# Trading the places of the queries' product and the small background instruction in odd steps of a recurrent cell

## What was changed

In odd steps the product with the queries goes from behind the second outer product to behind the first delta, and what the two background slots hold goes, both together, to where the product was. In every step the product is that of the state two steps back, where it was of the state one step back. The last tile has two products left over in place of one. In the tables of TensorE's slots, the first part of each half tile's sums comes one step later.

```diff
-SECOND_HALF_SUMS, FIRST_HALF_SUMS = (2, 6, 10, 14, 18, 22), (66, 70, 74, 78, 82, 86)
+SECOND_HALF_SUMS, FIRST_HALF_SUMS = (4, 6, 10, 14, 18, 22), (68, 70, 74, 78, 82, 86)
...
                 if there(j - 1) and not there(j):
+                    times_q(j - 1, STEPS - 2)
                     times_q(j - 1, STEPS - 1)
                     last_row_sums(j - 1)
                 for t in range(STEPS):
-                    before = (j, t - 1) if t else (j - 1, STEPS - 1)
+                    before = (j, t - 2) if t > 1 else (j - 1, STEPS - 2 + t)
+                    odd = t % 2 == 1
                     if there(j):
                         delta(j, t, 0)
-                    background(k, 2 * t)
+                    if not odd:
+                        background(k, 2 * t)
+                    elif there(j) and there(before[0]):
+                        times_q(*before)
                     if there(j):
                         outer(j, t, 0)
                         delta(j, t, 1)
                         add(j, t, 0)
-                    background(k, 2 * t + 1)
+                    if not odd:
+                        background(k, 2 * t + 1)
                     if there(j):
                         outer(j, t, 1)
-                        if there(before[0]):
-                            times_q(*before)
+                    if odd:
+                        background(k, 2 * t)
+                        background(k, 2 * t + 1)
+                    elif there(j) and there(before[0]):
+                        times_q(*before)
+                    if there(j):
                         add(j, t, 1)
```

## What the kernel has to compute

```python
x = x + 0.5 * ffn(layernorm(x))          # 64 experts of 128 -> 64 -> 128, top 8, and a shared one
x = x + cell(layernorm(x))
x = x + 0.5 * ffn(layernorm(x))

def step(S, inp):                        # 8 sequences of 256 rows in the inner function's names;
    k, v, q, beta = inp                  # here 2 sequences of 1024 rows, 8 heads, S is 32 x 32 each
    kn = k / (norm(k) + 1e-06)
    delta = v - einsum('bhij,bhj->bhi', S, kn)
    S = tanh(beta[..., None] * S + delta[..., None] * kn[..., None, :])
    Sq = einsum('bhij,bhj->bhi', S, q)
    return S, Sq * silu(Sq)
```

## The kernel as it stood

| | before |
|---|---|
| median of 3 runs | 1649.57 us |
| profiled execution, its own time | 1647.74 us |
| its span | 1646.0 us |
| VectorE (DVE) busy | 1551.8 us, 94% |
| ScalarE (ACT) busy | 1517.2 us, 92% |
| TensorE (PE) busy | 1168.8 us, 71% |
| chain that ended last | DVE 67%, issue 13%, ACT 6%, PE 5%, DMA 4% |

### One profiled run, no edit

The page is one execution under the profiler, slowest core; times in us unless marked ns, Lnnn a source line. Parts: engine busy times, 40 slices in busy tenths (PEclk is TensorE's granted clock), DMA queues, the critical chain, the costliest instruction groups (busy, mean ns, idle before and its releaser), DMA issues.

```text
span 1646.0 us, 39322 instructions
## 1 busy us (share of the span) xinstructions
PE 1168.8 (71%) x7100; PEld 1015.3 (62%) x7100; DVE 1551.8 (94%) x14494; ACT 1517.2 (92%) x7119; POOL 50.3 (3%) x59
## 2 busy tenths in 40 slices
PE   6476677776667777667777766777766777767686
PEld 6365566665556666556666655666655666666576
DVE  4599999999999999999999999999999999999993
ACT  3599999999999999999999999999999999999992
POOL 0000000000000000000000000000000000000000
PEclk9687699999999999999999999999999999996797
DMA  5734518081450907246090633709054270815400
GB/s 128 151 65 98 120 36 183 5 176 41 97 122 21 199 5 159 58 87 132 10 209 6 142 74 69 151 7 196 22 124 94 53 167 3 191 27 120 99 3 3
DMA packets 78827, 150.27 MB, mean 91 GB/s; under 512 B 53040, under 2 KB 62192, under 8 KB 62192
## 3 DMA queue, kind: packets, MB, share of 16 engines
q1 hardware_dynamic: 78576, 147.77, 42.2%
HBM read 142.41 MB, written 5.31 MB: 90 GB/s over the span
## 4 chain that ended last, share of the span: by engine, by line
DVE 67%; issue 13%; ACT 6%; PE 5%; DMA 4%; SPq 4%; POOL 0%; POOLq 0%; DVEq 0%; ACTq 0%
DVE PR L808 16%; DVE UU L820 14%; DVE WT L814 13%; DVE HG L756 8%; DVE PQ L828 7%; DVE DEL L808 5%; DMA QB<-query_rows 3%; SPq L295 2%; ACT QS L566 2%; ACT SR L573 2%; ACT qs_ps L566 1%; SPq L306 1%; PE acc_ps L401 1%; PE up L385 1%; PE up L386 1%
## 5 line engine op out<-in xcount | busy, mean ns | idle before, releaser
L385 PE MATMUL up<-XT,WU 128*128 128x256 f32 (+1 forms) x1152 | 366.9, 402 | 407.4 <-DVE HG L756 401.9
L808 DVE CUSTOM_DVE_ANT_0 PR<-SR,KB 128x33 f32<-128x33 f32 x4096 | 612.7, 186 | 17.8 <-ACT KB L556 7.3
L566 ACT ACTIVATE qs_ps<-SR,BN 128x32 f32<-128x32 f32 x2048 | 575.6, 281 | 9.8
L573 ACT ACTIVATE SR<-UU 128x64 f32<-128x64 f32 x2048 | 515.3, 252 | 39.2 <-DVE UU L820 20.9
L566 ACT ACTIVATE QS<-SR,BN 128x32 f32<-128x32 f32 x2048 | 532.4, 308 | 0.0
L385 PEld LDWEIGHTS up<-XT,WU 128*128 128x128 f32 x1152 | 183.1, 200 | 482.7 <-DVE HG L756 475.6
L814 DVE TENSOR_TENSOR WT<-KB,DEL 128x64 f32<-128x64 f32 x2048 | 439.4, 215 | 8.5 <-issue 0.2
L828 DVE TENSOR_TENSOR PQ<-SR,QB 128x128 f32<-128x128 f32 x1024 | 381.1, 372 | 4.6 <-DMA QB<-query_rows 4.2
L401 PE MATMUL acc_ps<-WD,HG 128*128 128x128 f32 x2048 | 341.8, 283 | 10.0 <-DVE HG L756 8.7
L401 PEld LDWEIGHTS acc_ps<-WD,HG 128*128 128x128 f32 x2048 | 319.0, 198 | 38.4 <-DVE HG L756 16.5
L808 DVE DVE_READ_ACCUMULATOR2_ANT DEL<- 128x1 f32 x4096 | 328.7, 80 | 0.6 <-issue 0.2
(11 more groups left out here) (95 smaller groups left out, 528.6 us busy)
## 6 DMA issues: line engine op xcount, KB each, us to landing
KB<-key_rows SPq DMA_DIRECT2D x256, 264.0 KB, 14.3
QB<-query_rows SPq DMA_DIRECT2D x256, 256.0 KB, 17.5
key_rows<-KT SPq DMA_DIRECT2D x64, 33.0 KB, 2.5
WU<-in_w_up SPq DMA_DIRECT2D x4, 512.0 KB, 6.8
WD<-in_w_down SPq DMA_DIRECT2D x4, 512.0 KB, 7.5
query_rows<-QT SPq DMA_DIRECT2D x64, 32.0 KB, 2.0
XA<-in_x SPq DMA_DIRECT2D x32, 32.0 KB, 2.1
out_y<-OT SPq DMA_DIRECT2D x32, 32.0 KB, 1.9
```

The source lines that it names most:

```text
L385: pe.matmul(to[:, cols], WU[:, e, :, :], XT[p % 2][:, both, :], start=True, stop=True)
L566: ins = act.activation(QS[h][:, hh, :], SR[:, (t - 1) % RING, g, 0:N], ACT.Identity, scale=beta[:, hh, h, t:t + 1])
L573: act.activation(SR[:, t % RING, g_of(h), 0:N], UU[:, g_of(h), :], ACT.Tanh).then_inc(s_done, 1)
L808: ins = dve.tensor_tensor_reduce(PR[:, g, :], SR[:, (t - 1) % RING, g, :], KB[:, t, g, :], 1.0, 0.0, ALU.mult, ALU.add, DEL[:, g:g + 1])
```

## On the chip

Slower: a run takes 2.1% more time than it did.

The kernel became slower: 1685.56 us (median of four runs, 1681.7 to 1685.88) against 1650.32 us for the kernel before (median of four runs), a ratio of 1.0211 with a 95% interval of 1.0194 to 1.0228. That is 35 us more, outside the forecast range of 1643 to 1668.

A forecast was written before the change was run, and what follows sets the result against it. VectorE (94% busy) and ScalarE (92%) pass half-states back and forth, so an odd step costs what VectorE issues plus what it waits for. Terms: 11 - 3 - 3 = +5 us, giving 1655 us, range 1643 to 1668.

The forecast's parts named there:

- With a small instruction present both holes stay filled, and the sum is even: In the 17 of a tile's 32 odd steps that hold a small instruction, the reordering neither gains nor loses time.
- The empty odd steps: Odd steps without a small instruction: lose 0.10 us, gain 0.06; about 0.045 us more in 15 steps of 16 tiles, 11 us.
- The wait for the query rows: The queries' product, taken a step later, waits little for its DRAM rows: of 4.2 us, an estimated 3 us back.
- More room for ScalarE: The later delta 1 of odd steps gives its tanh 0.10 us more room: an estimated 3 us back.
- The strongest way to the other side: ScalarE waits behind even steps are wider than shown; room worth 0.05 us in some 17 steps per tile (14 us): 1646 us.

## Afterwards

### Why the prediction was wrong

**The main cause.** The change moved small background instructions of odd steps some 0.85 us later in their step. In steps 45, 47, 51 and 53 of a tile these instructions prepare the next tile's cell inputs, in part through other engines, and the first instruction that uses GpSimd's answer, in the even step 52, kept its place. The sum of squares of the keys came 1.09 us into step 51 in place of 0.23; GpSimd then needs 1.66 us for the root, which had been ready 0.20 us ahead of its use; VectorE now stood still for 0.59 us in most tiles, with the recurrence behind it. The centred rows came 1.05 us into step 47 in place of 0.22, TensorE's transpose and ScalarE's copy of it were late, and with them a tanh that VectorE waits for. Of the 35 us lost, the trade made in the five odd steps 45 to 53 alone accounts for 21.5: the kernel took 1676.4 us with it, and 1654.9 us with no places traded but the two other parts of the change kept (the product taken one step later, and the first part of each half tile's sums one step later). Of these 21.5 us the traces show 16.8 in steps 47 to 54 of the inner tiles; another 2.7 lie in step 6, in tiles where TensorE had its lower clock. Traded in all other odd steps of the inner tiles, and not in these, it took 1659.7 us. With the cell inputs' instructions alone put back to their old places, the whole change took 1670.0 us.

**"With a small instruction present both holes stay filled, and the sum is even."** This is the step that failed. It counted what VectorE issues and left out who waits for the instruction's result. The first half held: steps 25 and 29, which hold a small instruction that no other engine waits for, take 1.39 us before and after. The conclusion did not: steps 48, 52 and 53, in which answers that such instructions ask of other engines are awaited or used, grew by 16 us in 14 tiles. The profile before gave the means to see it: GpSimd's root takes 1.66 us a time, the slot tables put its use three slots behind its source, and a step is about 1.5 us. The rule in the Trainium skill, "Perfetto Trace Analysis", section "Optimization Strategy", is to find what a gap on the busy engine waits for and to make that dependency start sooner or finish faster. The traces agree: the change made these dependencies start 0.8 to 0.9 us later, and the gap followed.

**The empty odd steps, about 11 us.** Odd steps without a small instruction were to lose 0.10 us, as the first half's addition comes later, and to gain 0.06 us on the way to the next delta. The mechanism was right and the size was not. Forecast were 0.045 us in each of 15 steps; the typical one, eight of the 15, went from 1.31 us to 1.33 us, 0.02 us. In one such step (tile 8, step 5) the way from the first addition to the next delta shrank from 0.60 us to 0.54, as forecast; the mis-sized term is the delay of the first addition, 0.08 us (0.71 us into the step before, 0.79 after) where 0.10 was forecast. A small error in one of two near numbers took half of their difference. Over the kernel with no places traded, all empty odd steps of the 14 inner tiles together grew by 1.5 us. Traded in the 27 other odd steps of the inner tiles, the places cost 4.8 us by the median, but in the trace of that run only 1.7 us of growth lie in empty odd steps, and 3.5 us in step 6.

**The wait for the query rows, 3 us back.** The product with the queries was to wait less for its rows from DRAM. Right in kind and size: 4.2 us fell to 0.8.

**More room for ScalarE, 3 us back.** The later second delta of odd steps was to give its tanh more room. Not seen. The median of 29 of the 32 even steps stayed the same to 0.01 us (all but 8, 48 and 52, which grew), and VectorE's wait for a tanh ahead of its delta rose from 6.1 us to 19.9.

**Lag and sums.** The prediction gave them no cost. With them alone the kernel took 1654.9 us, 4.4 us more than before. The first two parts of each half tile's sums now stand in neighbouring steps, and ScalarE waited 7.6 us for TensorE's `up` products where it had waited 1.1; step 8, where 2.7 us of these waits stand, went from a median of 1.53 us to 1.76. The sums were not put back alone, so how much is theirs and how much the lag's stays open.

**The first and the last tile.** The prediction left them out. They have gate products in odd steps too, and the change moves them later in the step, though the next silu of that ring of two buffers hangs on them. These tiles grew by 7.2 us; in the last one ScalarE waited 4.3 us, seven times, for an `up` product. The trade of places as a whole cost 30.7 us (1685.6 less 1654.9); if its parts add up, the other runs leave 4.4 us of it (30.7 less 21.5 and 4.8). That it is these tiles is read from the traces and was not run alone.

**The strongest way to the other side,** that room for ScalarE outweighs all and the kernel gets to 1646 us, did not come about; the change was forecast to be slower, and it was seven times as much slower as forecast (35 us against 5).

### What to carry to other kernels

When an instruction is moved on a busy engine, list first who waits for its result and how long the way back is; if it returns through another engine, its use has to move by as much as its source. An idle cost of zero in the profile before says only that the answer came in time, not by how much: here the slack was 0.20 us and the move 0.86. Where two instructions in a row depend on each other, one independent instruction between them uses time that would be lost. A second one in the same place gains nothing there, and leaves another such hole open.

### What the runs showed of the hardware

In these traces two VectorE instructions in a row cost less if the second doesn't need the first. A 128x64 outer product of 0.21 to 0.22 us lets an independent successor start 0.14 us after its own start (599.01 to 599.15), and one that waits for it 0.25 us (602.23 to 602.48) or 0.26 us (858.49 to 858.75) after it. An odd step has two places where an instruction needs the one just before it (two holes): between the first delta and its outer product, and between the second outer product and its addition. Two instructions can fill them, the product with the queries and the small background instruction. With both in one hole, whichever one it was, the 13 odd steps with a small instruction outside steps 47 to 54 grew by 0.13 us (product moved alone) and 0.10 us (background moved alone), and the kernel took 1694.4 and 1698.1 us: each half of the change alone is worse than both together.

The Trainium skill, "VectorE: DVE Perf Modes", section "The DRAIN you can't avoid", says that the next VectorE instruction does not start until the pipeline has emptied, and that one which is not held (made to wait for all ahead of it) starts earlier. The trace agrees: the independent successor started 0.08 us before the end of the outer product ahead of it, and the waiting one 0.03 us or more after its end. The same section reports that a semaphore after each of eight copies cost nothing extra. No run here shows that, since the instruction that waits also needs the other's result.

The longest stall of step 6 came with TensorE at its lower clock. In tile 14 after the change, this is the busy time of the engines by stretch (length, then PE, PEld, DVE, ACT, POOL with instructions, granted clock, DMA share, GB/s):

```profile
1441.00:1445.00 4.00, 1.84 (x12) 1.53 (x11) 3.27 (x33) 3.69 (x19) 0.00 (x0) 0.99 1.06 226
1445.00:1451.50 6.50, 5.55 (x22) 4.89 (x22) 6.43 (x62) 6.41 (x31) 0.00 (x0) 0.50 1.01 214
1451.50:1455.00 3.50, 3.50 (x24) 2.89 (x23) 1.43 (x14) 1.41 (x7) 0.00 (x0) 0.97 1.05 223
```

After a stretch in which TensorE was busy for 1.84 us of 4, it was granted 0.50, its level of 1.2 GHz, just as the sums came, and the silu of step 6 then waited 2.09 us:

```profile
1453.81 0.38 ACT L508 ACTIVATE HS<-up 128x256 f32<-128x256 f32 x1 [2.09 <-PE up L386]
```

In most tiles step 6 shows no such wait; its median was 1.52 us before and 1.53 us after.

In the traces of the six kernels with the later sums, steps 2 to 9 of an inner tile took more than 13 us six times, each time at a mean granted clock of 0.79 to 0.85. Where the clock was 1.00 they took 12.1 us at most. A low clock alone is not enough: in tile 1 these steps took 11.6 to 12.3 us at 0.76 to 0.81. The clock was not varied by itself, so that it makes the stall is read from the traces and not shown.
